# Folded dt weights behind the convolution, two B rows spread ahead of the deltas, one semaphore per weight: a Mamba and FP4 feed-forward block on eight cores

## Chip, cores, metric

One Trainium2 chip (trn2), all 8 cores, no data between them: each core gets 2 of the 16 sequences and the same weights. The metric is the device time of the slowest core, in microseconds, for one execution.

## Reference

```python
xn = layernorm(x)                                   # 16 x 256 x 128, D_INNER 256, 16 states
x_in, z = split(xn @ in_proj_w.T, 2)                # x_in and z: 256 channels each
x_in = silu(causal_conv(x_in, conv_w, 4 taps) + conv_b)
delta_in, B, C = split(x_in @ x_proj_w.T)           # 256, 16, 16
delta = softplus(delta_in @ dt_proj_w.T + dt_proj_b)
h = exp(delta * -exp(A_log)) * h + delta * B * x_in # per time step, 16 states a channel
y = sum_s(h * C) + D * x_in
mamba = (y * silu(z)) @ out_proj_w.T
hid = silu(fp4(xn) @ fp4(w_gate).T) * (fp4(xn) @ fp4(w_up).T)   # 352 hidden
out = x + mamba + fp4(hid) @ fp4(w_down).T          # fp4: blocks of 16, quantised and back
```

## The kernel before

Channels lie on partitions in two halves of 128; the 512 tokens of a core (2 sequences of 256) lie along the free axis. The 32 scans of 512 steps (2 halves, 16 states) run on VectorE as 8 groups of 4 states: `STEPS` is 8, group n has half n // 4. Each engine has one instruction stream, written out by hand in program order, and hands work on by semaphores; nothing is reordered across the lines.

**TensorE** (L721). It starts with matmuls on the identity, turns the dt weight (L783, after `delta_in` of 32, that is the x_proj weight and the dt weight), turns the in_proj weight (L785, after `conv_in` of 32, so the weight and the convolution's columns), and turns the normalised tokens into `xnT` (L794). Since no nonlinearity stands between x_proj and dt_proj, their product is folded into one 256 x 256 weight in `dA_ps[0]`: four products `delta_weights(kb, c)` (L787), three of them ahead of the x product (L804) and the fourth behind the turned taps (L806). Small weights and out_proj are turned into `dA_ps[1]` (L810 to L815). Then come the convolution of half 0 (L817), the product that gives B and C rows (L823), the two delta products (L827) and four matmuls that spread the B rows of states 0 to 3 over all partitions (L831). In the group loop (L906), `turn_states` turns the scanned states, `sum_states` sums them with C, `turn_down` turns w_down in group 1, and `keep_warm` runs four matmuls whose result nobody reads in groups 1 to 3.

**ScalarE** (L321) evicts the turned weights, scales the taps, applies both SiLUs of the convolution (L387, L390), copies the B and C rows (L394), applies the softplus twice (L396, L398), and then for each scan one exponential (L339) with copies of turned states between (L346). `move_down` (L401) copies the turned w_down at the end of group 2.

**VectorE** (L462) normalises, convolves half 1 (L506 to L512), quantises with GpSimd, multiplies the first state group's inputs (`first_dbx`, L548), scans (L564), and quantises the hidden values between scans (`exponent` is L231, `step_up` L234, `step_off` L235).

**GpSimd** (L660) forms the other groups' scan inputs from the B rows (L697), two instructions a group; behind those of group 3 it waits for `turned_down` (L707) before it scales the hidden values (`by_rcp`, L230), because both use the same buffer.

**SyncE** (L270) issues the transfers; as soon as the B and C rows are copied it writes them to DRAM and reads each back as broadcast rows `b_rows` (L289).

A line of a helper is what the profile prints: the turns of L767 and the products of L773 serve many callers.

Of the kernel before, what the change touches and what calls it, by code (L numbers as in the profile page):

```python
# [50 lines left out]
def mamba_ffn_program(nc, x, in_proj_w, conv_w, conv_b, x_proj_w, dt_proj_w, dt_proj_b, A_log, D,  # L51
# [11 lines left out]
    with ExitStack() as ctx:  # L63
# [29 lines left out]
        small_T = sb("small_T", [P, 4 * STATES + 3 * HALVES + DI])  # L93
# [4 lines left out]
        woT = small_T[:, 4 * STATES + 3 * HALVES:].rearrange("p (c n) -> p c n", c=HALVES)  # L98
# [46 lines left out]
        delta_in = sem("delta_in")  # L145
# [100 lines left out]
        def gate_bank(t):  # L246
            return (turn_ps[0], turn_ps[1], misc_ps[0], misc_ps[1])[t]

        def up_bank(t):
            return (turn_ps[0], turn_ps[1], misc_ps[0], misc_ps[1])[t]  # L250
# [9 lines left out]
        def b_bank(s):  # L260
            return (*y_ps, *misc_ps)[s]
# [8 lines left out]
        def _(sp):  # L270
            sp.dma_start(x_sb[:, :, :], x_t).then_inc(x_loaded, 16)
            sp.dma_start(xp_nat[:, :, :], x_proj_w[0:DI, :].rearrange("(c p) k -> p c k", p=P)).then_inc(delta_in, 16)
            sp.dma_start(in_nat[:, :, :], in_proj_w.rearrange("(c p) k -> p c k", p=P)).then_inc(conv_in, 16)
# [47 lines left out]
        def _(act):  # L321
            act.preload_act_table_set("natural_log_exp_and_others")
            act.dma_start(dtw_nat[:, :, :], dt_proj_w.rearrange("(c p) k -> p c k", p=P)).then_inc(delta_in, 16)
# [35 lines left out]
            act.wait_ge(conv_in, 32)  # L359
# [34 lines left out]
            act.copy(bc_copies[:, :], y_ps[0][:, :]).then_inc(moved["bc"], 1)  # L394
            act.wait_ge(made["delta"], 1)
# [5 lines left out]
            def move_down():  # L401
# [60 lines left out]
        def _(dve):  # L462
# [40 lines left out]
            dve.wait_ge(made["x"], 1)  # L503
            tap = lambda k: conv_col[:, 1, k:k + 1]
# [96 lines left out]
            for n in range(STEPS):  # L601
                for j in range(SG):
                    if n == 0 and j == 0:
                        for s in range(SG - 1):
                            first_dbx(s)
                        dve.wait_ge(dbx_first, 2)
# [114 lines left out]
        def _(pe):  # L721
# [60 lines left out]
            pe.wait_ge(delta_in, 32)  # L782
# [192 lines left out]
```

## Time and profile before

| | |
|---|---|
| median of 3 runs | 89.82 us (89.74 to 89.87) |
| the profiled execution | 89.64 us |
| its span, slowest core (core 3) | 87.9 us |
| spans of the cores | 84.1 to 87.9 us |
| busy on core 3: TensorE, VectorE, ScalarE, GpSimd | 72.1, 72.9, 58.0, 57.2 us |

The span runs from the first to the last instruction of a core; the execution has some time around it. Busy shares are averages over stages with different limits, so they don't tell what a stage waits for. The weight turns, the convolution and the deltas fill the first 26 us or so; from there to about 80 us the scans run.

### The profile page before, as it was taken

The numbers are of one execution on the slowest core, as the hardware profiler recorded it, in microseconds if no ns is written. First come the engines' busy times: TensorE is split into PE (matmuls) and PEld (weight loads), VectorE is DVE, ScalarE is ACT, GpSimd is POOL, SyncE is SP. The second block draws the span as 40 slices with busy tenths as digits, with TensorE's granted clock in tenths as the row PEclk, the third lists the DMA queues.
The fourth block names the chain that finished last, engine by engine and source line by source line (L and its number), as shares of the span: only waits on it lengthen the run. The fifth ranks groups of instructions, "written<-read, shape, count | busy, mean of one in ns | idle before, by whom it ended". The sixth has DMA issues, their size and how long they took to land.

```text
span 87.9 us, 1533 instructions; the slowest of 8 cores (84.1 to 87.9 us)
## 1 busy us (share of the span) xinstructions
PE 72.1 (82%) x585; PEld 49.1 (56%) x585; DVE 72.9 (83%) x101; ACT 58.0 (66%) x103; POOL 57.2 (65%) x35
## 2 busy tenths in 40 slices
PE   3945899999998999871999990499499997998970
PEld 2304575533424456661885840486089996996860
DVE  0006994999969999999999889999998949999950
ACT  5002761989369999987689960668399999874000
POOL 6700008231991299499399999999999999945000
PEclk9999999999999999998589999999999999999999
DMA  0989960000158759954996000075000000000004
GB/s 7 176 255 244 340 265 0 0 0 0 30 54 162 267 121 233 240 133 160 380 403 246 24 0 0 0 257 220 0 7 0 0 0 0 7 0 0 0 0 119
DMA packets 6258, 9.56 MB, mean 109 GB/s; under 512 B 1510, under 2 KB 4556, under 8 KB 6124
## 3 DMA queue, kind: packets, MB, share of 16 engines
q1 hardware_dynamic: 5980, 9.22, 34.4%
q10 hardware_dynamic: 272, 0.26, 1.3%
q8 instruction: 4, 0.07, 0.3%
q14 instruction: 2, 0.02, 0.1%
HBM read 8.07 MB, written 1.41 MB: 108 GB/s over the span
## 4 chain that ended last, share of the span: by engine, by line
DMA 30%; DVE 20%; PE 14%; ACT 12%; issue 12%; SPq 6%; POOL 3%; POOLq 0%
DMA b_rows<-bc_rows_dram 15%; DVE hs L564 11%; DMA x_sb<-in_L_attn_x 7%; DMA c_diag_dram<-bc_copies 7%; PE misc_ps L773 5%; ACT dA_ps L339 4%; ACT hT L346 3%; PE dA_ps L789 3%; POOL fp_quotients L230 3%; DVE dbx L580 2%; SPq L291 2%; SPq L302 2%; DMA bc_rows_dram<-bc_copies 2%; PE misc_ps L883 2%; DVE fp_quotients L234 2%
## 5 line engine op out<-in xcount | busy, mean ns | idle before, releaser
L697 POOL TENSOR_TENSOR dbx<-u,b_rows 128x1024 f32<-128x1024 f32 x14 | 36.3, 2619 | 6.3 <-DMA b_rows<-bc_rows_dram 4.9
L564 DVE TENSOR_TENSOR_SCAN hs<-dA_ps,dbx 128x512 f32<-128x512 f32 x30 | 34.8, 1204 | 1.4 <-ACT dA_ps L339 1.4
L339 ACT ACTIVATE dA_ps<-dt,A_col 128x510 f32<-128x510 f32 x30 | 20.7, 700 | 7.7 <-DVE hs L564 7.5
L733 PE MATMUL turn_ps<-ident,hs 128*128 128x128 f32 x112 | 16.9, 296 | 8.1 <-DVE hs L564 7.7
L733 PEld LDWEIGHTS turn_ps<-ident,hs 128*128 128x128 f32 x112 | 14.4, 197 | 12.1 <-DVE hs L564 10.4
L346 ACT COPY hT<-turn_ps 128x512 f32<-128x512 f32 x28 | 15.3, 599 | 1.9 <-PE turn_ps L733 1.5
L230 POOL TENSOR_TENSOR fp_quotients<-fp_values,ffn_scale 128x1120 f32<-128x1120 f32 x1 | 2.1, 2096 | 9.8 <-DVE ffn_scale L228 9.8
L756 PE MATMUL y_ps<-hT,c_diag 128*32 128x128 f32 x224 | 8.0, 291 | 0.0
L756 PEld LDWEIGHTS y_ps<-hT,c_diag 128*32 128x32 f32 x224 | 6.5, 145 | 1.1 <-issue 0.5
L466 DVE BATCH_NORM_STATS2 stats<-x_sb 128x6 f32<-128x128 f32 x4 | 0.9, 280 | 6.9 <-DMA x_sb<-in_L_attn_x 6.9
L762 PE MATMUL misc_ps<-ident 128*128 128x512 f32 x12 | 5.7, 601 | 0.0
L237 POOL TENSOR_TENSOR fp_quotients<-fp_quotients,ffn_scale 128x384 f32<-128x384 f32 (+1 forms) x3 | 3.3, 1096 | 3.3 <-DVE fp_quotients L235 3.3
L779 PE MATMUL misc_ps<-ident 128*128 128x512 f32 x4 | 3.8, 1101 | 1.5 <-POOL ident L663 1.5
L231 DVE TENSOR_SCALAR fp_steps<-fp_quotients 128x1120 int32<-128x1120 int32 (+1 forms) x2 | 4.2, 2076 | 0.8 <-POOL fp_quotients L230 0.8
L351 ACT ACTIVATE rstd<-meanvar 128x4 f32<-128x4 f32 x1 | 0.2, 205 | 6.2 <-DVE meanvar L469 6.2
L235 DVE SCALAR_TENSOR_TENSOR fp_quotients<-fp_steps,fp_quotients 128x384 f32<-128x384 f32 (+2 forms) x3 | 3.7, 1230 | 0.0
L773 PE MATMUL misc_ps<-xnT,convT 128*128 128x512 f32 x8 | 3.6, 592 | 0.0
L773 PE MATMUL misc_ps<-xnT,inT 128*128 128x512 f32 x6 | 3.2, 642 | 0.3 <-DVE dbx L553 0.3
L789 PE MATMUL dA_ps<-dtwT,xp_nat 128*128 128x256 f32 x8 | 3.4, 571 | 0.0
L580 DVE TENSOR_TENSOR dbx<-hs,b_rows 128x512 f32<-128x512 f32 x4 | 3.3, 867 | 0.0
L878 PE MATMUL misc_ps<-downT,hqT 128*128 128x128 f32 (+1 forms) x24 | 3.0, 274 | 0.0
L767 PE MATMUL turn_ps<-ident,dtw_nat 128*128 128x128 f32 x4 | 1.1, 435 | 2.3 <-DMA xp_nat<-in_L_attn_x_proj_w 2.3
(142 smaller groups left out, 130.5 us busy)
## 6 DMA issues: line engine op xcount, KB each, us to landing
b_rows<-bc_rows_dram SPq DMA_DIRECT2D x10, 512.0 KB, 8.8
c_diag_dram<-c_diag SPq DMA_DIRECT2D x1, 1024.0 KB, 4.8
c_diag<-c_diag_dram SPq DMA_DIRECT2D x1, 768.0 KB, 12.4
x_sb<-in_L_attn_x SPq DMA_DIRECT2D x1, 256.0 KB, 6.2
dtw_nat<-in_L_attn_dt_proj_w ACTq DMA_DIRECT2D x1, 256.0 KB, 5.2
xp_nat<-in_L_attn_x_proj_w SPq DMA_DIRECT2D x1, 256.0 KB, 6.3
in_nat<-in_L_attn_in_proj_w SPq DMA_DIRECT2D x1, 256.0 KB, 5.3
c_diag<-c_diag_dram SPq DMA_DIRECT2D x1, 256.0 KB, 6.8
```

Of the source, the lines that this page charges most:

```text
L230: by_rcp = lambda eng, sc, src, q: eng.tensor_tensor(blk(q), blk(src), wide(sc, 2), ALU.mult)
L231: exponent = lambda eng, q, stp: eng.tensor_scalar(stp.bitcast(I32), q.bitcast(I32), EXP_BITS, STEP_BITS, ALU.bitwise_and, ALU.bitwise_or)
L339: act.activation(cols(dA_bank(m)[:, :]), cols(dt[:, half, :]), ACT.Exp, scale=A_col[:, half, s:s + 1]).then_inc(exp_done, 1)
L346: act.copy(hT[:, n % 2, 4 * q:4 * q + 4, :].rearrange("p o d -> p (o d)"), turn_ps[q % 2][:, :]).then_inc(hT_moved, 1)
L564: dve.tensor_tensor_scan(out=hs[n % 3][:, TOK * j:TOK * j + TOK], data0=dA_bank(m)[:, :], data1=dbx[n % 3][:, j, :], initial=0.0, op0=ALU. ...
L580: dve.tensor_tensor(prod[:, j, :], hs[(STEPS - 1) % 3][:, TOK * j:TOK * j + TOK], c_rows[:, j, :], ALU.mult).then_inc(multiplied, 1)
L697: pool.tensor_tensor(dbx[n % 3][:, 2 * p:2 * p + 2, :], u[:, half, :].unsqueeze(1).broadcast_to([P, 2, TOK]), b_rows[:, SG * sg + 2 * p:SG ...
L733: last = pe.transpose(turn_ps[q % 2][:, o * P:o * P + P], cols[:, 4 * q + o, :], ident[:, :])
L756: last = pe.matmul(y, lhsT=by_off(c_diag[:, sg, :])[:, off, :], rhs=hT[:, n % 2, off, :], start=False, stop=(n in (NSG - 1, STEPS - 2) and ...
L762: pe.matmul(bank_in[:, :], lhsT=ident[:, :], rhs=ident[:, :].unsqueeze(1).broadcast_to([P, TILES, P]), start=True, stop=True)
L773: last = pe.matmul(ps, lhsT=l, rhs=r, start=(k == 0), stop=(k == len(lhs) - 1))
L789: return pe.matmul(dA_ps[0][:, DI * kb:DI * kb + DI], lhsT=xp_nat[:, c, kb * P:kb * P + P], rhs=dtwT[:, c, :], start=(c == 0), stop=(c == 1))
```

## The change

Products that folded the dt weight ahead of the convolution stand behind it, except the first: one between the convolution and the B/C product, two behind the B/C product. The spread of B rows of states 0 and 1 stands ahead of the delta products, those of states 2 and 3 behind; the banks that hold spread rows, z and the gate and up products change with it, and z of half 1 is made first. The copy of the folded weight and the D diagonal on ScalarE come behind the B/C copy. out_proj has a bank and a tile of its own: it is turned in group 1, after w_down, and copied with it. The identity matmuls of `keep_warm` write the bank of w_down instead of `misc_ps[1]` and so stand ahead of `turn_down` (and of `start_y(1)`). Each weight's transfer has its own semaphore.

```diff
-        small_T = sb("small_T", [P, 4 * STATES + 3 * HALVES + DI])
+        small_T = sb("small_T", [P, 4 * STATES + 3 * HALVES])
-        woT = small_T[:, 4 * STATES + 3 * HALVES:].rearrange("p (c n) -> p c n", c=HALVES)
+        woT = sb("woT", [P, HALVES, P])
-        delta_in = sem("delta_in")
+        in_in = sem("in_in")
+        xp_in = sem("xp_in")
+        dtw_in = sem("dtw_in")
+        turned_wo = sem("turned_wo")
+        moved_wo = sem("moved_wo")
...
         def gate_bank(t):
-            return (turn_ps[0], turn_ps[1], misc_ps[0], misc_ps[1])[t]
+            return (turn_ps[0], turn_ps[1], misc_ps[1], misc_ps[0])[t]
...
         def b_bank(s):
-            return (*y_ps, *misc_ps)[s]
+            return (y_ps[0], misc_ps[1], y_ps[1], misc_ps[0])[s]
...
         @block.scalar
-            act.copy(small_T[:, :], dA_ps[1][:, 0:4 * STATES + 3 * HALVES + DI]).then_inc(moved_small, 1)
-            act.wait_ge(turned_delta, 1)
-            act.copy(deltaT[:, :, :].rearrange("p c e -> p (c e)"), dA_ps[0][:, :]).then_inc(moved_deltaT, 1)
+            act.copy(small_T[:, :], dA_ps[1][:, 0:4 * STATES + 3 * HALVES]).then_inc(moved_small, 1)
             act.wait_ge(moved_small, 1)
-            for d in range(HALVES):
-                last = act.activation(D_diag[:, d, :], ident[:, :], ACT.Copy, scale=D_col[:, d:d + 1])
-            last.then_inc(D_ready, 1)
             act.wait_ge(conv_step, TAPS)
...
             act.copy(bc_copies[:, :], y_ps[0][:, :]).then_inc(moved["bc"], 1)
+            act.wait_ge(turned_delta, 1)
+            act.copy(deltaT[:, :, :].rearrange("p c e -> p (c e)"), dA_ps[0][:, :]).then_inc(moved_deltaT, 1)
+            for d in range(HALVES):
+                last = act.activation(D_diag[:, d, :], ident[:, :], ACT.Copy, scale=D_col[:, d:d + 1])
+            last.then_inc(D_ready, 1)
             act.wait_ge(made["delta"], 1)
...
                 last.then_inc(moved_down, 1)
+                act.wait_ge(turned_wo, 1)
+                act.copy(woT[:, :, :].rearrange("p c n -> p (c n)"), misc_ps[1][:, 0:DI]).then_inc(moved_wo, 1)
...
-                for e in range(HALVES):
-                    act.wait_ge(made["z"], e + 1)
+                for i, e in enumerate((1, 0)):
+                    act.wait_ge(made["z"], i + 1)
...
         @block.tensor
-            pe.wait_ge(delta_in, 32)
+            pe.wait_ge(dtw_in, 16)
             turn(turn_ps[1], [dtw_nat[:, e, c * P:c * P + P] for c in range(2) for e in range(2)]).then_inc(turned_dtw, 1)
-            pe.wait_ge(conv_in, 32)
+            pe.wait_ge(in_in, 16)
             turn(y_ps[1], [in_nat[:, c, :] for c in (1, 2, 3)]).then_inc(turned_in, 1)
...
             pe.wait_ge(moved_dtw, 1)
-            for kb, c in ((0, 0), (0, 1), (1, 0)):
-                delta_weights(kb, c)
+            pe.wait_ge(xp_in, 16)
+            delta_weights(0, 0)
...
             turn(y_ps[0], [tap_nat[:, k, :] for k in range(TAPS)]).then_inc(turned_taps, 1)
-            delta_weights(1, 1).then_inc(turned_delta, 1)
...
-            for d in range(HALVES):
-                at = 4 * STATES + 3 * HALVES + d * P
-                last = pe.transpose(dA_ps[1][:, at:at + P], wo_nat[:, d * P:d * P + P], ident[:, :])
-            last.then_inc(turned_small, 1)
             pe.wait_ge(moved_taps, 1)
             product(misc_ps[0][:, :], [convT[:, k, :] for k in range(TAPS)],
                     [xnT[:, :, k:k + SEQ] for k in range(TAPS)]).then_inc(made["x"], 1)
+            delta_weights(0, 1)
...
             last.then_inc(made["bc"], 1)
+            delta_weights(1, 0)
+            delta_weights(1, 1).then_inc(turned_delta, 1)
...
+            pe.wait_ge(moved["bc"], 1)
+            b_over(0)
+            pe.wait_ge(conv_step, TAPS)
+            b_over(1)
             pe.wait_ge(moved_deltaT, 1)
             for half, ps in enumerate((y_ps[1], misc_ps[0])):
                 product(ps[:, :], [deltaT[:, k, half * P:half * P + P] for k in range(HALVES)],
                         [x_in[:, k, :] for k in range(HALVES)]).then_inc(made["delta"], 1)
-            for s in range(SG):
...
+            pe.wait_ge(dt_done, 1)
+            b_over(2)
+            pe.wait_ge(dt_done, 2)
+            b_over(3)
...
                 last.then_inc(turned_down, 1)
+                pe.wait_ge(hid_done, TILES)
+                turn(misc_ps[1], [wo_nat[:, d * P:d * P + P] for d in range(HALVES)]).then_inc(turned_wo, 1)
...
-            for half in range(HALVES):
-                pe.wait_ge(dbx_first, 3 + half)
+            for half in (1, 0):
+                pe.wait_ge(dbx_first, (4, 2)[half])
...
                 if n == 0:
                     start_y(0)
+                if 1 <= n <= 3:
+                    if n == 2:
+                        pe.wait_ge(moved_down, 1)
+                    keep_warm(y_ps[1])
                 if n == 1:
                     turn_down()
                 if n == 3:
                     start_y(1)
-                if 1 <= n <= 3:
-                    if n == 2:
-                        pe.wait_ge(moved_down, 1)
-                    keep_warm(misc_ps[1])
```

`b_over(s)` is the body of the loop over states at L831 to L835, unchanged. VectorE waits for the convolution's columns by itself (`conv_in` of 16) before L506, and for `dbx_first` of 3 instead of 2 before it clears columns of both y banks (L606).

## Rows read from the trace of the kernel before

**Rows 1.** List of cores: span and mean granted TensorE clock
```profile
core 1: 87.1 us, clock 0.937
core 3: 87.9 us, clock 0.981
```

**Rows 2.** Chain of waits of core 1, front: start us, us, what
```profile
11.79 2.56 PE dA_ps L789 x6
14.36 1.11 PE misc_ps L773 x2
15.47 0.44 PE y_ps L767 x4
15.90 0.43 PE dA_ps L789 x2
...
16.99 3.44 PE misc_ps L773 x8
20.42 1.91 PE y_ps L823 x4
22.33 1.72 PE y_ps L773 x4
24.05 1.72 PE misc_ps L773 x4
25.76 1.11 PE y_ps L834 x4
```

**Rows 3.** Stretches of core 1: length, TensorE busy, granted clock, DMA
```profile
14.10:14.70 0.60, 0.60 (x2) 0.50 0.00 0
14.70:16.80 2.10, 2.10 (x13) 0.99 0.00 0
...
42.00:45.40 3.40, 3.06 (x32) 0.51 0.94 388
```

**Rows 4.** Timeline of core 1, 46 to 53 us: start, us, instruction, idle before
```profile
46.83 0.49 PE L848 MATMUL y_ps<-ident,fp_quotients 128*128 128x128 f32 x3
...
47.16 1.88 PE L762 MATMUL misc_ps<-ident 128*128 128x512 f32 x4
47.47 2.59 POOL L230 TENSOR_TENSOR fp_quotients<-fp_values,qh_scale 128x1408 f32<-128x1408 f32 x1 [0.82 <-PE y_ps L848]
47.54 0.61 ACT L404 COPY downT<-y_ps 128x128 f32<-128x128 f32 x3
...
50.02 2.40 POOL L697 TENSOR_TENSOR dbx<-u,b_rows 128x1024 f32<-128x1024 f32 x1
...
51.01 2.17 DVE L231 TENSOR_SCALAR fp_steps<-fp_quotients 128x1408 int32<-128x1408 int32 x1
```

**Rows 5.** Timeline of core 1, 14 to 26 us
```profile
14.39 2.10 POOL L230 TENSOR_TENSOR fp_quotients<-fp_values,ffn_scale 128x1120 f32<-128x1120 f32 x1 [10.61 <-DVE ffn_scale L228]
...
16.17 0.35 DVE L226 TENSOR_SCALAR qx_scale<-qx_scale 128x32 f32<-128x32 f32 x1
...
17.84 0.37 ACT L377 COPY bcT<-dA_ps 128x256 f32<-128x256 f32 x1
...
18.04 0.74 DVE L511 SCALAR_TENSOR_TENSOR conv_x<-misc_ps,conv_col,conv_x 128x506 f32<-128x506 f32 x1
...
18.43 0.60 ACT L381 COPY deltaT<-dA_ps 128x512 f32<-128x512 f32 x1
...
25.80 0.69 ACT L398 ACTIVATE dt<-misc_ps,small_T 128x512 f32<-128x512 f32 x1 [1.03 <-PE misc_ps L773]
```

**Rows 6.** Timeline of core 4, TensorE: the turn of the in weight
```profile
9.80 0.90 PE L767 MATMUL y_ps<-ident,in_nat 128*128 128x128 f32 x3 [2.79 <-DMA conv_col<-in_L_attn_conv_w]
```

**Rows 7.** Timeline of core 3, GpSimd and TensorE, 43 to 51 us
```profile
43.56 4.71 POOL L697 TENSOR_TENSOR dbx<-u,b_rows 128x1024 f32<-128x1024 f32 x2 [1.38 <-DVE hs L564]
...
45.85 0.49 PE L848 MATMUL y_ps<-ident,fp_quotients 128*128 128x128 f32 x3
...
48.23 2.60 POOL L230 TENSOR_TENSOR fp_quotients<-fp_values,qh_scale 128x1408 f32<-128x1408 f32 x1
```

More of the change, by code:

```diff
@@ L246, in gate_bank @@
         def gate_bank(t):
-            return (turn_ps[0], turn_ps[1], misc_ps[0], misc_ps[1])[t]
+            return (turn_ps[0], turn_ps[1], misc_ps[1], misc_ps[0])[t]
         def up_bank(t):
-            return (turn_ps[0], turn_ps[1], misc_ps[0], misc_ps[1])[t]
+            return (turn_ps[0], turn_ps[1], misc_ps[1], misc_ps[0])[t]
         def hq_bank(c):
@@ L271, in _ @@
             sp.dma_start(x_sb[:, :, :], x_t).then_inc(x_loaded, 16)
-            sp.dma_start(xp_nat[:, :, :], x_proj_w[0:DI, :].rearrange("(c p) k -> p c k", p=P)).then_inc(delta_in, 16)
-            sp.dma_start(in_nat[:, :, :], in_proj_w.rearrange("(c p) k -> p c k", p=P)).then_inc(conv_in, 16)
+            sp.dma_start(xp_nat[:, :, :], x_proj_w[0:DI, :].rearrange("(c p) k -> p c k", p=P)).then_inc(xp_in, 16)
+            sp.dma_start(in_nat[:, :, :], in_proj_w.rearrange("(c p) k -> p c k", p=P)).then_inc(in_in, 16)
             sp.dma_start(conv_col[:, :, :], conv_w.rearrange("(c p) o k -> p c (o k)", p=P)).then_inc(conv_in, 16)
@@ L322, in _ @@
             act.preload_act_table_set("natural_log_exp_and_others")
-            act.dma_start(dtw_nat[:, :, :], dt_proj_w.rearrange("(c p) k -> p c k", p=P)).then_inc(delta_in, 16)
+            act.dma_start(dtw_nat[:, :, :], dt_proj_w.rearrange("(c p) k -> p c k", p=P)).then_inc(dtw_in, 16)
             def expo(n, j):
@@ L358, in _ @@
             act.copy(inT[:, :], y_ps[1][:, 0:3 * P]).then_inc(moved_in, 1)
-            act.wait_ge(conv_in, 32)
+            act.wait_ge(in_in, 16)
+            act.wait_ge(conv_in, 16)
             for k in range(TAPS):
@@ L503, in _ @@
             dve.wait_ge(made["x"], 1)
+            dve.wait_ge(conv_in, 16)
             tap = lambda k: conv_col[:, 1, k:k + 1]
@@ L605, in _ @@
                             first_dbx(s)
-                        dve.wait_ge(dbx_first, 2)
+                        dve.wait_ge(dbx_first, 3)
                         for half in range(HALVES):
@@ L810, in _ @@
                 pe.transpose(dA_ps[1][:, 32 * c:32 * c + 32], xp_bc_nat[:, c * P:c * P + P], ident[0:32, 0:32])
-            pe.transpose(dA_ps[1][:, 4 * STATES:4 * STATES + 3 * HALVES], cols_nat[:, :], ident[0:3 * HALVES, 0:3 * HALVES])
-            for d in range(HALVES):
-                at = 4 * STATES + 3 * HALVES + d * P
-                last = pe.transpose(dA_ps[1][:, at:at + P], wo_nat[:, d * P:d * P + P], ident[:, :])
-            last.then_inc(turned_small, 1)
+            pe.transpose(dA_ps[1][:, 4 * STATES:4 * STATES + 3 * HALVES], cols_nat[:, :], ident[0:3 * HALVES, 0:3 * HALVES]
+                         ).then_inc(turned_small, 1)
             pe.wait_ge(moved_taps, 1)
@@ L825, in _, with b_over @@
             last.then_inc(made["bc"], 1)
+            delta_weights(1, 0)
+            delta_weights(1, 1).then_inc(turned_delta, 1)
+            def b_over(s):
+                rows = slice(2 * STATES * s, 2 * STATES * (s + 1))
+                pe.matmul(b_bank(s)[:, :], lhsT=ident[rows, 2 * STATES * s + s:2 * STATES * s + s + 1].broadcast_to([2 * STATES, P]),
+                          rhs=bc_copies[rows, :], start=True, stop=True).then_inc(b_made, 1)
+            pe.wait_ge(moved["bc"], 1)
+            b_over(0)
+            pe.wait_ge(conv_step, TAPS)
+            b_over(1)
             pe.wait_ge(moved_deltaT, 1)
@@ L829, in _ @@
                         [x_in[:, k, :] for k in range(HALVES)]).then_inc(made["delta"], 1)
-            for s in range(SG):
-                pe.wait_ge(*((moved["bc"], 1), (dt_done, 1), (dt_done, 2), (conv_step, TAPS))[s])
-                rows = slice(2 * STATES * s, 2 * STATES * (s + 1))
-                pe.matmul(b_bank(s)[:, :], lhsT=ident[rows, 2 * STATES * s + s:2 * STATES * s + s + 1].broadcast_to([2 * STATES, P]),
-                          rhs=bc_copies[rows, :], start=True, stop=True).then_inc(b_made, 1)
+            pe.wait_ge(dt_done, 1)
+            b_over(2)
+            pe.wait_ge(dt_done, 2)
+            b_over(3)
             def turn_gate_up(m):
@@ L940, in _ @@
                     pe.wait_ge(gated, 1)
+                    pe.wait_ge(moved_wo, 1)
                     out_mamba(yg[:, 0, :], woT[:, 0, :], (0, 1))
```

## Prediction, made before the changed kernel ran

> **What bounds the kernel now.** The list of cores comes first: the program ends with its slowest core, core 3 at 87.9 us, with core 1 at 87.1 behind it [rows 1]. The profiled execution took 89.64 us, so 1.7 us lie around the span; the median of the three runs, 89.82, is 0.2 above it. Core 3 is late for a reason of its own (below), so I work the sum out on core 1, whose chain of waits is made of just what the change moves.
>
> The chain is read next, from the front. From 11.79 to 25.77 it is TensorE alone, matmul behind matmul: three folded products, the x product, the turned taps, the fourth folded product, the small turns, the convolution, the B/C product and the two delta products [rows 2]. The first three folded products take 2.56 us, 0.85 each; the fourth takes 0.43. The granted clock says why: 0.50 (1.2 GHz) up to 14.7 us, full (2.4 GHz) behind it [rows 3]. So work that stands ahead of 14.7 costs double.
>
> Then the timeline of the fourth state group's start, 46 to 53 us. GpSimd's large quantising product (L230) sat idle 0.82 us for TensorE's turn of w_down (L848); right behind that turn stand four keep-warm matmuls (L762) for which nobody waits; ScalarE copies the turned weight (L404) and only then issues the exponentials of group 3 [rows 4]. VectorE's L231 needs L230: it starts at 51.01, takes 2.17 us and ends at 53.18, 0.76 behind the end of GpSimd's first state product (50.02 plus 2.40). From there VectorE works almost without a gap to the end. Two places set the time, then: the TensorE chain of the front, and the moment at which w_down has been turned.
>
> **The front, part by part.** Core 1, from the end of the xn transposes at 11.79 [rows 2]. One folded product instead of three: to 12.64. The x product is two of the matmuls of which four take 1.72 at full clock, so 0.86, and 1.72 at half: to 14.36, the moment at which it starts today, because the clock is still low. The taps (0.44 at full clock) straddle the rise of the clock: to about 15.0, instead of 15.90. Today the ScalarE copy of the taps is covered by the fourth folded product (0.43) and the small and output-weight turns; now only some 0.3 us of small turns are left (of the 0.66 from 16.33 to 16.99), TensorE waits some 0.4 for the copy, and the convolution starts at about 15.65 instead of 16.99 (1.34 earlier) and ends at 19.09.
>
> What was taken out comes back behind it. The second folded product (0.43 at full clock) stands between convolution and B/C product: 19.52. The B/C product takes 1.9 less the wait in it: to 21.35, instead of 22.33. Here VectorE limits the gain: its small L226 ended at 16.52, just behind GpSimd's L230 (14.39 plus 2.10), and although x comes 1.1 earlier, L226 will again wait for that end, so the last tap step (18.04 plus 0.74) and the SiLU behind it don't move [rows 5]. Next the last two folded products, 0.86: 22.2. Then the two spread B rows, which today stand behind the deltas: 1.11 with the drain, 0.85 taken, as for two products of this width: 23.05. The deltaT copy, 0.60 on ScalarE [rows 5], is now queued behind the table load and the B/C copy, and runs beside the spreads; without that cover it would cost 0.6. The two delta products, 3.44: 26.5, against 25.77 today. The second softplus waits for exactly that (1.03 us idle [rows 5]), and table load, exponentials, SiLUs and the gate products follow it in ScalarE's order. So the front loses 0.72; of this I take 0.65, since z for half 1 may now start one delta earlier and VectorE no longer waits for the first spread row.
>
> Bounds of this term: were the clock full from the start, the SiLU of half 0 would still wait for the VectorE chain, and the B/C product would end at 21.1, a loss of 0.4. Were the clock low into the convolution, half of its 3.44 us would be paid twice: a loss of 2.4. I take 0.65, as the row of the clock has the rise at 14.7 under nearly the same load.
>
> What this moves beside the path: the B/C rows leave for DRAM about 0.9 earlier, so GpSimd's first state products start earlier; on core 1 they aren't what L230 waits for. Splitting the semaphores lets the dt and in weights be turned sooner; TensorE then only waits for xn. On cores where the turn of the in weight waited for the convolution's columns (core 4: 2.79 us idle, most of it before xn was there [rows 6]) it is a gain, an estimated 0.5 to 1 us; core 1 isn't one of them. Fewer columns in the small copy save 0.1 to 0.2 on ScalarE off the path. The D diagonal is needed only by group 0's y; no cost.
>
> **The middle.** keep_warm now stands ahead of the turn of w_down (both use y_ps[1]). Four matmuls of 0.43 are 1.71 us (1.88 with the drain [rows 4]) put in front of turned_down. L230 follows that semaphore by program order, so it starts 1.71 later, and with it the two state products behind it on GpSimd. ScalarE waits at L404 as well, 1.5 longer than now, and then adds the copy of woT (nearest row: the 256-column copy, 0.37 [rows 5]; 0.3 of it counts when it follows another). Queued behind this wait are the exponentials of group 3 and, through them, VectorE's scans: they come about 1.8 later. Of the two, L230 decides: L231 ends 0.76 behind the end of the first state product after L230, whatever VectorE does meanwhile. Cost 1.71.
>
> The row shows an L231 of 2.17 us that ends with a GpSimd product. The Trainium skill (SBUF — State Buffer, section "Who interferes with whom") has it that VectorE in a two-port mode and GpSimd lock each other out for a whole instruction, and the one that issues first wins. The trace agrees (0.76 behind that end). Without the lock the scans' 1.83 would count and the sum be 0.1 higher.
>
> No row shows anything that gives the 1.71 back: VectorE is near full from L231 on. Bounds: nothing, if L230 isn't what waits (core 3), to 1.83.
>
> **Sum.** Core 1: 87.1 + 0.65 + 1.71 = 89.5. Core 3 today waits for B rows, not for w_down: L848 starts at 45.85 and would release L230 0.64 later, as on core 1, at 46.5, while L230 starts at 48.23, right behind the two products of group 3, whose 1.38 us of idle time are put down to scans that were long done, so to a b_rows transfer [rows 7]. That slack of 1.74 covers the 1.71, so core 3 gains only the front's loss: 87.9 + 0.65 = 88.5. Slowest is then core 1 at 89.5, with 1.7 around it 91.2 in a profiled execution; with part of the 0.2 between that and the median, **91.3 us**.
>
> **Rivals.**
> *Only the front counts.* If the slowest core is of core 3's kind, late B rows hide the keep-warm matmuls: 89.64 + 0.65 = 90.3. For it: core 3 is the slowest today. Against it: the change sends the rows earlier. Chance 0.18.
>
> *The front wins.* If B rows hold L230 on the slowest core and the delta chain is not later than now, the earlier B/C rows (0.9 us) reach L230: 89.64 - 0.9 = 88.7. Place: L230's release. It decides when turned_down comes before GpSimd's third state pair has ended, which asks for TensorE to be through its turns 1.7 earlier. For it: cores that waited for the convolution's columns start sooner. Against: the lock of L226, and the 0.82 idle at L230. Chance 0.14.
>
> *Nothing moves.* Slack and loss cancel, within 0.2% (about what a measurement of this kernel can tell from no change): 89.8. Chance 0.06.
>
> *The clock stays low.* The weights are turned sooner, TensorE then stands idle until xn, and two folded products of early load are gone; the row at 42.0 to 45.4 has 0.51 after TensorE had stood idle [rows 3]. If a quarter to a half of the convolution runs at 1.2 GHz, 0.9 to 1.7 us come on top, in the middle 92.6. Chance 0.12. The Trainium skill (TensorE: Matmul & The Clock Gate, section "What's actually happening") calls the half rate the default that activity releases, a rule against removing early work; the rows agree.
>
> **How the numbers follow.** Forecast as summed: 0.50, between 90.7 and 91.9. Slower by over 0.2%: 0.50 + 0.18 + 0.12 = 0.80; same 0.06; faster 0.14. The range reaches below the case of the front alone (90.0 with that term at its bound of 0.4, 0.3 less for what the early weight turns give other cores) and to the middle of the low clock: 89.7 to 92.7.
>
> **What would show it.** Right: L230 of 1408 columns idle for L848, with keep_warm just before it; ScalarE idle before L404; the second softplus later relative to xnT than today's 14 us; the convolution earlier relative to it. Wrong: L230 released by a b_rows transfer on the slowest core; the x product in 1.0 us, so the clock was up; no idle VectorE before group 3's first scan.

## The result, and the profile after

| | before | after |
|---|---|---|
| median, same chip | 89.78 us (6 runs) | 94.36 us (6 runs, 92.24 to 97.72) |
| ratio | 1 | 1.0338, 95% interval 1.0264 to 1.0411 |
| profiled execution | 89.64 us | 93.67 us |
| its span, slowest core | 87.9 us (core 3) | 91.9 us (core 3) |

The kernel became slower by 3.4%; on the 89.82 us shown before that is 92.9 us, where 91.3 (89.7 to 92.7) was forecast. The executions in which a die ran disturbed are left out of the ratio; those that count took 92.24, 92.53 (a seventh, not in the median) and 93.06 us.

The list of cores, span and mean granted clock (answers [rows 1]):

```profile
core 1: 88.8 us, clock 0.962
...
core 3: 91.9 us, clock 0.907
...
core 6: 91.2 us, clock 0.906
```

Core 3 and core 6 have the lowest clock and are the last; core 1 lies only 1.6 us above its span of before.

The timeline of core 1 in the front (start us, us, instruction, idle before it; answers [rows 2, 5]):

```profile
11.11 1.06 PE L797 MATMUL dA_ps<-dtwT,xp_nat 128*128 128x256 f32 x2
...
11.99 2.08 PE L781 MATMUL misc_ps<-xnT,inT 128*128 128x512 f32 x2
...
13.86 1.06 PE L775 MATMUL y_ps<-ident,tap_nat 128*128 128x128 f32 x4
...
15.59 3.70 PE L781 MATMUL misc_ps<-xnT,convT 128*128 128x512 f32 x8 [0.26 <-ACT convT L378]
...
19.56 1.88 PE L828 MATMUL y_ps<-x_in,bcT 128*128 128x512 f32 x4
...
20.04 1.28 ACT L391 ACT_TABLE_LOAD   x1
...
21.28 1.03 PE L797 MATMUL dA_ps<-dtwT,xp_nat 128*128 128x256 f32 x4
...
21.48 0.59 ACT L394 COPY bc_copies<-y_ps 128x512 f32<-128x512 f32 x1 [0.16 <-PE y_ps L828]
...
22.24 0.69 PE L836 MATMUL y_ps<-bc_copies,ident 32*128 32x512 f32 x1
...
22.34 0.58 ACT L396 COPY deltaT<-dA_ps 128x512 f32<-128x512 f32 x1 [0.28 <-PE dA_ps L797]
...
23.30 1.98 PE L781 MATMUL y_ps<-x_in,deltaT 128*128 128x512 f32 x4
...
25.11 1.88 PE L781 MATMUL misc_ps<-x_in,deltaT 128*128 128x512 f32 x4
...
27.03 0.69 ACT L403 ACTIVATE dt<-misc_ps,small_T 128x512 f32<-128x512 f32 x1 [1.03 <-PE misc_ps L781]
```

Read it from the end. The second softplus (27.03) waits for the second delta product, the deltas start at 23.30, and ahead of them stand the lines that matter: the last two folded products (21.28), the B/C copy (21.48), the spread rows (22.24) and the deltaT copy (22.34). ScalarE's table load (20.04) is over at 21.32; the B/C copy waits 0.16 us more, for the B/C product. Before, deltaT was copied at 18.43 and the deltas started at 22.17 on the same core, while the table load was still running. From the first folded product to the second softplus it is 11.11 to 27.03, 15.92 us, against 11.59 to 25.80, 14.21, before: 1.71 us more. The convolution starts 4.48 us after that first product instead of 5.23 (0.75 earlier); from its start to the second softplus it is 11.44 us instead of 8.98 (2.46 more).

The granted clock, stretches of core 1 and then of core 3 (PE busy, weight loads, VectorE, ScalarE, GpSimd, clock, DMA; answers [rows 3]):

```profile
14.70:15.30 0.60, 0.60 (x5) 0.39 (x3) 0.60 (x2) 0.34 (x1) 0.60 (x1) 0.50 0.00 0
15.30:16.80 1.50, 1.24 (x4) 0.67 (x4) 1.50 (x3) 1.48 (x2) 0.71 (x1) 0.98 0.00 0
```

```profile
14.60:19.10 4.50, 4.24 (x9) 2.04 (x9) 4.50 (x9) 3.08 (x5) 2.08 (x2) 0.50 0.00 0
19.10:29.00 9.90, 9.90 (x28) 4.40 (x27) 6.01 (x11) 4.79 (x8) 4.46 (x4) 1.00 0.27 82
```

On core 1 the clock is at 0.50 (1.2 GHz) until 15.3, 0.6 us later than before; counted from the first folded product the rise comes after 4.2 us instead of 3.1. On core 3 it stays there until 19, so the whole convolution ran at half rate, in 5.50 us instead of 3.70:

```profile
15.39 5.50 PE L781 MATMUL misc_ps<-xnT,convT 128*128 128x512 f32 x8 [0.26 <-ACT convT L378]
```

The timeline of core 1 in the middle (answers [rows 4]):

```profile
46.71 1.88 PE L770 MATMUL y_ps<-ident 128*128 128x512 f32 x4
...
48.43 0.49 PE L864 MATMUL y_ps<-ident,fp_quotients 128*128 128x128 f32 x3
...
48.96 0.59 ACT L409 COPY downT<-y_ps 128x128 f32<-128x128 f32 x3 [0.41 <-PE y_ps L864]
49.07 2.60 POOL L234 TENSOR_TENSOR fp_quotients<-fp_values,qh_scale 128x1408 f32<-128x1408 f32 x1 [1.96 <-PE y_ps L864]
49.44 0.39 ACT L412 COPY woT<-misc_ps 128x256 f32<-128x256 f32 x1
```

Here the keep-warm matmuls stand ahead of the turn of w_down, GpSimd's quantising product starts 0.64 behind that turn, having sat idle 1.96 us for it, and ScalarE waits and then copies woT for 0.39. On core 3 the slack of [rows 7] is gone: GpSimd was through with group 3 at 46.90 and then stood idle 5.30 us for the turn.

```profile
42.20 4.70 POOL L705 TENSOR_TENSOR dbx<-u,b_rows 128x1024 f32<-128x1024 f32 x2 [1.90 <-DMA b_rows<-bc_rows_dram]
52.20 2.61 POOL L234 TENSOR_TENSOR fp_quotients<-fp_values,qh_scale 128x1408 f32<-128x1408 f32 x1 [5.30 <-PE y_ps L864]
```

On core 4 the turn of the in weight no longer waits for the convolution's columns [rows 6], but for the in weight itself: 6.4 us of idle time in sum, 3.04 ahead of the matmuls and 3.35 ahead of their weight loads. It starts at 9.11 instead of 9.80; that the semaphore did this, and not an earlier transfer, isn't shown (idle of those who wait, us and times):

```profile
  DMA in_nat<-in_L_attn_in_proj_w: 6.4, 2
```

### The profile page after: what moved, and what is told of

Same layout as the page of the kernel before. It is cut to its first block, busy times and chain, and to the rows that moved or that the text cites. A ratio compares the mean times of both kernels' runs of the same rounds, so it can differ in the third digit from the quotient of the medians.

```text
span 91.9 us, 1539 instructions; the slowest of 8 cores (88.0 to 91.9 us)
## 1 busy us (share of the span) xinstructions
PE 76.4 (83%) x585; PEld 51.2 (56%) x585; DVE 72.4 (79%) x101; ACT 58.3 (63%) x104; POOL 56.8 (62%) x35
## 4 chain that ended last, share of the span: by engine, by line
PE 35%; DVE 25%; ACT 18%; issue 10%; DMA 8%; SPq 1%
DVE hs L572 16%; PE misc_ps L781 13%; DMA in_nat<-in_L_attn_in_proj_w 8%; ACT dA_ps L343 5%; PE turn_ps L741 4%; ACT hT L350 3%; PE dA_ps L797 2%; DVE dbx L588 2%; DVE fp_steps L235 2%; PE y_ps L781 2%; PE y_ps L764 2%; PE y_ps L775 2%; PE y_ps L770 2%; PE y_ps L828 2%; PE misc_ps L901 2%
## 5 line engine op out<-in xcount | busy, mean ns | idle before, releaser
L741 PE MATMUL turn_ps<-ident,hs 128*128 128x128 f32 x112 | 17.5, 305 | 6.6 <-DVE hs L572 5.7
L350 ACT COPY hT<-turn_ps 128x512 f32<-128x512 f32 x28 | 15.3, 595 | 1.9 <-PE turn_ps L741 1.5
L764 PE MATMUL y_ps<-hT,c_diag 128*32 128x128 f32 x224 | 9.0, 314 | 0.0
L234 POOL TENSOR_TENSOR fp_quotients<-fp_values,ffn_scale 128x1120 f32<-128x1120 f32 x1 | 2.1, 2095 | 9.8 <-DVE ffn_scale L232 9.8
L764 PEld LDWEIGHTS y_ps<-hT,c_diag 128*32 128x32 f32 x224 | 7.2, 149 | 1.1 <-ACT hT L350 0.3
L234 POOL TENSOR_TENSOR fp_quotients<-fp_values,qh_scale 128x1408 f32<-128x1408 f32 x1 | 2.6, 2607 | 5.3 <-PE y_ps L864 5.3
L781 PE MATMUL misc_ps<-xnT,convT 128*128 128x512 f32 x8 | 5.5, 852 | 0.3 <-ACT convT L378 0.3
L770 PE MATMUL y_ps<-ident 128*128 128x512 f32 x12 | 5.6, 593 | 0.0
L787 PE MATMUL misc_ps<-ident 128*128 128x512 f32 x4 | 3.8, 1101 | 1.5 <-POOL ident L671 1.5
L781 PE MATMUL misc_ps<-xnT,inT 128*128 128x512 f32 x6 | 4.0, 775 | 0.0
L781 PEld LDWEIGHTS misc_ps<-xnT,convT 128*128 128x128 f32 x8 | 2.1, 281 | 2.9 <-issue 2.5
L235 DVE TENSOR_SCALAR fp_steps<-fp_quotients 128x1120 int32<-128x1120 int32 (+1 forms) x2 | 3.2, 1590 | 0.0
```

The lines of the kernel that those rows point to most:

```text
L234: by_rcp = lambda eng, sc, src, q: eng.tensor_tensor(blk(q), blk(src), wide(sc, 2), ALU.mult)
L235: exponent = lambda eng, q, stp: eng.tensor_scalar(stp.bitcast(I32), q.bitcast(I32), EXP_BITS, STEP_BITS, ALU.bitwise_and, ALU.bitwise_or)
L350: act.copy(hT[:, n % 2, 4 * q:4 * q + 4, :].rearrange("p o d -> p (o d)"), turn_ps[q % 2][:, :]).then_inc(hT_moved, 1)
L741: last = pe.transpose(turn_ps[q % 2][:, o * P:o * P + P], cols[:, 4 * q + o, :], ident[:, :])
L764: last = pe.matmul(y, lhsT=by_off(c_diag[:, sg, :])[:, off, :], rhs=hT[:, n % 2, off, :], start=False, stop=(n in (NSG - 1, STEPS - 2) and ...
L770: pe.matmul(bank_in[:, :], lhsT=ident[:, :], rhs=ident[:, :].unsqueeze(1).broadcast_to([P, TILES, P]), start=True, stop=True)
```

## The experiments

Two stretches carry the readings below: on each core, from the convolution's start to the second softplus ("front", 8.98 us on all eight cores before, 11.44 to 11.72 after where the convolution took 3.7 us), and from scan 8 to scan 14 ("middle"). Before, the middle was 8.9 us on cores whose clock stayed up there, 9.8 to 10.0 where a stretch of low clock fell into it, and 11.5 on core 3, where group 3's products came late; after, it is 10.2 on three cores and 11.7 on the five with a low stretch. All else is alike: from the second softplus to scan 4 it is 11.13 us in every kernel here, and scans 14 to 31 take 27.5. Intervals are 95%.

**1. The middle alone.** The kernel before, with the keep-warm matmuls (two in the program, of which each is two rows of the profile) ahead of the turn:

```diff
                 if n == 1:
+                    keep_warm(y_ps[1])
                     turn_down()
...
-                if 1 <= n <= 3:
+                if 2 <= n <= 3:
```

> The kernel before with one part of the change alone: in group 1 the four keep-warm matmuls stand ahead of the turn of w_down, in the bank of w_down; front, out_proj and everything else are as before. Theory A (two orders cost, and the clock on top): L230 of the hidden values starts about 1.7 us later behind L848 on most cores, group 3's first scan waits about 1.5 us for its exponential, and the kernel is 1.5 to 2.0 us slower than before (91.0 to 91.5). Theory B (the group-3 wait comes from out_proj's turn and copy, which stand before the exponentials): at most 0.3 us slower. Theory C (all of the loss is TensorE's clock, set by the front's lack of early work): no more than 0.3 us slower, since the front is untouched.

Measured: ratio 1.0127 (1.003 to 1.0225), so about 1.1 us where theory A had 1.5 to 2.0 and the two others at most 0.3. The front stays at 8.98. The middle becomes 10.2 us on the cores whose clock stayed up and 11.5 to 11.7 on the others, as in the changed kernel. Core 3:

```profile
44.78 1.88 PE L762 MATMUL y_ps<-ident 128*128 128x512 f32 x4
...
47.13 2.60 POOL L230 TENSOR_TENSOR fp_quotients<-fp_values,qh_scale 128x1408 f32<-128x1408 f32 x1 [0.76 <-PE y_ps L848]
```

The order of [rows 4] is turned round: the quantising product sat idle 0.76 for the turn, which came behind the keep-warm matmuls. So this term is 1.25 us at full clock (10.18 less 8.93) and 1.5 to 1.8 with a low stretch. It is less at full clock because L230 had slack there: on core 4 before, the turn would have released it at 45.5, and it started at 45.97, when VectorE's scale (L627) was ready.

**2. The front alone.** The changed kernel with turn_down first, one keep_warm behind it and out_proj's turn and copy behind that (woT is copied at the end of group 3):

```diff
+                if n == 1:
+                    turn_down()
+                    keep_warm(misc_ps[1])
+                    turn_wo()
-                if 1 <= n <= 3:
+                if 2 <= n <= 3:
                     if n == 2:
                         pe.wait_ge(moved_down, 1)
                     keep_warm(y_ps[1])
-                if n == 1:
-                    turn_down()
```

> The changed kernel with that part undone: in group 1 w_down is turned first, then the keep-warm matmuls run in the other bank, then out_proj is turned; its copy on ScalarE comes one group later. Theory A: ScalarE no longer waits 1.5 us at the copy of w_down, L230 starts 1.7 us earlier, and 1.7 to 2.2 us of the loss go (changed kernel minus that), leaving 1.0 to 1.5 us above the kernel before for the front. Theory B: the copy of out_proj is out of the way, so 0.3 us go. Theory C: nothing goes.

Measured: 1.0108 (0.9968 to 1.0248), from two executions, so the time alone doesn't tell this kernel from the one before. The middle is back at 8.92 us, and 9.95 to 10.0 with a low stretch. Core 1:

```profile
46.61 0.49 PE L868 MATMUL y_ps<-ident,fp_quotients 128*128 128x128 f32 x3
...
47.69 2.59 POOL L234 TENSOR_TENSOR fp_quotients<-fp_values,qh_scale 128x1408 f32<-128x1408 f32 x1 [1.57 <-DVE qh_scale L639]
...
52.00 1.39 DVE L235 TENSOR_SCALAR fp_steps<-fp_quotients 128x1408 int32<-128x1408 int32 x1
```

The quantising product doesn't wait for the turn any more. `exponent` (L235) takes 1.39 us instead of 2.06 only because it starts later within GpSimd's state product (50.24 to 52.63): it ends 0.76 behind that product, as in [rows 4]. The front is not back: 11.44 to 12.01. The two losses can be taken back apart, as the sum had them.

**3. A higher clock ahead of the convolution.** The changed kernel with two matmuls of 512 columns on the identity between the turns of the dt weight and the in weight:

```diff
+            for _ in range(2):
+                pe.matmul(misc_ps[0][:, :], lhsT=ident[:, :], rhs=ident[:, :].unsqueeze(1).broadcast_to([P, TILES, P]),
+                          start=True, stop=True)
             pe.wait_ge(in_in, 16)
```

> The changed kernel with two more identity matmuls (results unused) between the turn of the dt weight and the turn of the in weight, where TensorE stands idle for 2 to 3 us. Theory C, and A's part on the clock: the granted clock is full by the convolution on every core, the convolution's eight matmuls take 3.7 us everywhere (5.5 on the two cores where it ran at half clock), and the kernel is 1 to 2 us faster than the changed one. If only the order counts (theory A without the clock): within 0.3 us of the changed kernel, or slower by what the fill delays the in weight.

Measured: 1.0304 (1.0203 to 1.0404), so hardly better than the change. Yet the clock was up: the convolution took 3.7 us on all cores and started 3.4 to 3.6 us after the first folded product on seven cores. Core 4, whose convolution is among the earliest:

```profile
13.38 3.70 PE L781 MATMUL misc_ps<-xnT,convT 128*128 128x512 f32 x8 [0.39 <-ACT convT L378]
...
14.30 1.64 DVE L230 TENSOR_SCALAR qx_scale<-qx_scale 128x32 f32<-128x32 f32 x1
...
18.30 0.72 ACT L387 ACTIVATE x_in<-conv_x,small_T 128x512 f32<-128x512 f32 x1 [3.17 <-DVE conv_x L519]
...
21.16 0.59 ACT L394 COPY bc_copies<-y_ps 128x512 f32<-128x512 f32 x1 [0.26 <-PE y_ps L831]
```

The convolution ends at 17.08, and on this core nobody can use that. VectorE's small L230 took 1.64 us beside GpSimd's product (0.35 in [rows 5]), the last tap step came behind it, ScalarE's first SiLU waited 3.17 us for it, and the B/C copy ended at 21.75. The VectorE chain, named in the prediction as the bound of the gain [rows 5], holds it. The other cores say the same: from the first row statistics to the second softplus it is 19.5 us on each of cores 1, 3, 5 and 6, whether the convolution started at 13.95 or at 15.21; in the changed kernel it was 19.7 to 19.8 on cores 1, 5 and 7.

**4. The folded products' place.** The changed kernel with all folded products, the deltaT copy and the D diagonal back ahead of the convolution:

```diff
-            delta_weights(0, 0)
+            for kb, c in ((0, 0), (0, 1), (1, 0)):
+                delta_weights(kb, c)
...
+            delta_weights(1, 1).then_inc(turned_delta, 1)
...
-            delta_weights(0, 1)
...
-            delta_weights(1, 0)
-            delta_weights(1, 1).then_inc(turned_delta, 1)
```

> The changed kernel with the four folded products, the copy of the folded weight and the D diagonal back in their old places; the two spread rows still stand ahead of the deltas, and the middle is as changed. Theory A: from the end of the xn transposes to the second softplus the front takes about 14.9 us (14.0 before, plus 0.85 to 1.06 for the spread rows) instead of 15.7 or, with a slow convolution, 18; the kernel is 0.8 to 1.5 us faster than the changed one. Theory C: with the early work back the clock rises before the convolution on all cores, 1.5 to 2 us faster on the slowest. If the folded products' place doesn't matter: within 0.3 us.

Measured: 1.0301 (1.0202 to 1.04); the front 11.17 us on six cores and 11.4 on the other two, with no folded product left in it. The 0.8 us or more that theories A and C put on the products did not come back: while the pair stands ahead of the deltas, the products' place costs 0.3.

**5 and 6. The spread pair's place.** The middle back as in 2 and the folded products back as in 4; in 6 the pair stands behind the delta products too, the only difference of the two kernels:

```diff
-            pe.wait_ge(moved["bc"], 1)
-            b_over(0)
-            pe.wait_ge(conv_step, TAPS)
-            b_over(1)
             pe.wait_ge(moved_deltaT, 1)
             for half, ps in enumerate((y_ps[1], misc_ps[0])):
...
+            pe.wait_ge(moved["bc"], 1)
+            b_over(0)
+            pe.wait_ge(conv_step, TAPS)
+            b_over(1)
             pe.wait_ge(dt_done, 1)
```

> The changed kernel with the keep-warm matmuls and out_proj's turn back behind the turn of w_down, and with the folded products, the deltaT copy and the D diagonal back ahead of the convolution; the two spread B rows still stand ahead of the delta products. Theory A (in the front it is the spread pair's place that costs: TensorE waits there for ScalarE's softplus table load and the B/C copy): from the start of the convolution to the second softplus 11.1 to 11.3 us as in the run with the folded products ahead, where before it was 8.98; 90.5 to 91.5 us. Rival B (in the front the folded products behind the convolution cost): 9 to 9.9 us for that stretch, 89.2 to 89.8 us.

> As the run before it, and the two spread B rows of states 0 and 1 also stand behind the delta products again, so that of the change only the semaphores, the banks and the later out_proj are left. Theory A: the stretch from the start of the convolution to the second softplus falls back to 8.9 to 9.1 us and the time to 89.0 to 89.8 us, so the difference to the run with the pair ahead is 1.5 to 2.2 us. Rival B: the pair costs only its own 1.06 us of TensorE, the difference is 0.8 to 1.1 us. Rival C (the banks or the semaphores cost): the time stays over 90 us with the stretch at 9.0.

Measured, on the same chip against the same runs of the kernel before: 1.0192 (1.0132 to 1.0251) with the pair ahead, 0.9959 (0.9919 to 0.9999) with it behind. The front is 11.17 us on five cores of the first (11.5, 12.2 and 16.2 on the others, the last with the clock low from 20.43 to 27.26) and 9.08 on seven of the second (9.19 on the eighth). On core 3 the convolution starts at the same 15.38 in both. The pair ahead:

```profile
15.38 3.70 PE L785 MATMUL misc_ps<-xnT,convT 128*128 128x512 f32 x8
...
19.82 1.28 ACT L396 ACT_TABLE_LOAD   x1
...
21.12 0.59 ACT L399 COPY bc_copies<-y_ps 128x512 f32<-128x512 f32 x1
...
21.76 0.69 PE L838 MATMUL y_ps<-bc_copies,ident 32*128 32x512 f32 x1 [0.77 <-ACT bc_copies L399]
...
22.81 1.98 PE L785 MATMUL y_ps<-x_in,deltaT 128*128 128x512 f32 x4
...
26.55 0.69 ACT L403 ACTIVATE dt<-misc_ps,small_T 128x512 f32<-128x512 f32 x1 [1.03 <-PE misc_ps L785]
```

The pair behind:

```profile
18.96 2.02 PE L833 MATMUL y_ps<-x_in,bcT 128*128 128x512 f32 x4
...
19.83 1.28 ACT L396 ACT_TABLE_LOAD   x1
...
20.82 1.88 PE L785 MATMUL y_ps<-x_in,deltaT 128*128 128x512 f32 x4
...
21.12 0.59 ACT L399 COPY bc_copies<-y_ps 128x512 f32<-128x512 f32 x1
...
24.46 0.69 ACT L403 ACTIVATE dt<-misc_ps,small_T 128x512 f32<-128x512 f32 x1 [1.03 <-PE misc_ps L785]
```

deltaT is copied by 17.62 in both (17.02 + 0.60), and the B/C copy starts at 21.12 in both. With the pair behind, the deltas run from 20.82, right behind the B/C product and beneath the copy. With it ahead they can't start before the copy has ended (21.71) and the pair has run (1.05): 22.81. That is 1.99 for the deltas and 2.09 for the softplus, and 2.3% of the time. Rival B of run 6, the pair's own 1.06 us, falls: the wait for the copy costs as much again as the matmuls. So does rival C, the banks and semaphores. The table load hardly matters: the B/C product ends at 20.98, so the copy could have started 0.1 us sooner without it.

**7. The folded products and their copy alone.** As the changed kernel with the middle back, and only the pair moved back as in 6:

> The changed kernel with the middle back, and only the spread pair moved back behind the delta products; the folded products and the deltaT copy stay behind the convolution. Theory A in its fuller form (the deltaT copy, queued behind the table load and the B/C copy on ScalarE, holds the deltas as well): the deltas still start only at the end of that copy, some 7.3 us behind the start of the convolution, so the stretch to the second softplus is 10.4 to 10.9 us instead of 11.4, and 90.0 to 90.8 us. Rival B (the pair alone holds the deltas): 9.3 to 9.6 us for the stretch, 89.3 to 89.8 us.

Measured: 1.009 (1.0037 to 1.0143); the front 11.13 us on five cores, so 0.31 less than with the pair ahead, where I expected 0.5 to 1.0. Core 0:

```profile
20.98 0.59 ACT L394 COPY bc_copies<-y_ps 128x512 f32<-128x512 f32 x1 [0.16 <-PE y_ps L832]
...
21.84 0.59 ACT L396 COPY deltaT<-dA_ps 128x512 f32<-128x512 f32 x1 [0.28 <-PE dA_ps L801]
...
22.48 1.99 PE L785 MATMUL y_ps<-x_in,deltaT 128*128 128x512 f32 x4 [0.68 <-ACT deltaT L396]
...
26.22 0.69 ACT L403 ACTIVATE dt<-misc_ps,small_T 128x512 f32<-128x512 f32 x1 [1.03 <-PE misc_ps L785]
```

The deltas now wait for the deltaT copy. ScalarE is through with the B/C copy at 21.57 and then stands idle 0.28 us for the last folded product (L801), so here it is the products behind the B/C product and the copy of their result that hold the deltas. What the copy's place in ScalarE's queue would cost with the products ahead wasn't tried. With runs 2, 5 and 6 this is a table of two by two (us, the value that most or the fastest cores share):

| | folded products and deltaT copy ahead of the convolution | behind it |
|---|---|---|
| pair behind the deltas | 9.08 | 11.13 |
| pair ahead of the deltas | 11.17 | 11.44 |

Either move alone costs 2.05 to 2.09, the second adds 0.3. Both keep the deltas from following the B/C product, and their waits overlap: in the changed kernel the last two folded products run while the pair would wait for the B/C copy, and the deltaT copy runs beside the pair.

**8. The same fill in the kernel before.** Two more matmuls ahead of the in weight's turn, as in 3:

> The kernel before with two more matmuls of 512 columns on the identity between the turns of the dt weight and of the in weight, so that TensorE has work while it waits for the in weight. If the clock of the front is what holds the deltas (rival), the folded products take 0.43 us instead of 0.85, the second softplus comes 1.0 to 1.7 us earlier after the xn transposes and the time falls to 88.0 to 88.5 us. If VectorE's convolution chain, locked against the GpSimd product beside it, and ScalarE's order behind it hold them (theory A), the softplus comes at most 0.5 us earlier: 88.8 to 89.5 us.

Measured: 1.0108 (1.0068 to 1.0148), slower; both theories missed. From the first folded product to the second softplus it is 12.7 to 12.8 us on six cores, against 13.2 to 14.9 before (14.2 on core 1), so the clock is worth something there. But TensorE runs in order, and the fill is itself in the way. Core 1:

```profile
8.33 3.12 PE L785 MATMUL misc_ps<-ident 128*128 128x512 f32 x4
...
11.88 0.78 PE L797 MATMUL turn_ps<-ident,xn 128*128 128x128 f32 x4
```

The fill, at half clock, holds the turn of the in weight to 11.24, and the tokens, which VectorE had normalised by 10.5, are turned behind it. From the first row statistics (7.01) to the second softplus (25.19) it is 18.18 us, against 18.04 before (7.76 to 25.80). On core 2, the slowest, the fill started late, behind a late x_proj weight: it ran from 10.07, held the turn of the in weight to 13.30, and the tokens, normalised by 10.53, were turned from 13.63.

**9. The turn of w_down the other way.** The kernel before, with `turn_down` at the end of group 0:

```diff
                 if n == 0:
                     start_y(0)
-                if n == 1:
                     turn_down()
```

> The kernel before with the turn of w_down moved the other way: to the end of group 0's turns, one group earlier, everything else as it was. If the release of GpSimd's large quantising product by that turn sets the middle (theory A), the product starts up to 0.8 us earlier on cores where it waited for the turn, as soon as GpSimd's products of group 3 and VectorE's scale are done, and the stretch from scan 8 to scan 14 goes from 9.8 to 10.0 us towards 8.9 on cores with a low clock in the middle; 88.6 to 89.4 us where the kernel before has 89.6. If transfers of B rows or the scans themselves set it (rival), the stretch stays where it was and the time within 0.2%.

Measured: 0.9963 (0.9916 to 1.0009). On six cores the middle is 8.9 to 9.3 us, as theory A says; on cores 0 and 1, which were the last, it is 10.6 and 11.1, as the rival says. Core 0:

```profile
39.09 0.55 PE L848 MATMUL y_ps<-ident,fp_quotients 128*128 128x128 f32 x3
...
42.78 4.70 POOL L697 TENSOR_TENSOR dbx<-u,b_rows 128x1024 f32<-128x1024 f32 x2 [1.77 <-DMA b_rows<-bc_rows_dram]
...
47.45 2.60 POOL L230 TENSOR_TENSOR fp_quotients<-fp_values,qh_scale 128x1408 f32<-128x1408 f32 x1
```

The turn is done at 39.6 and the product starts at 47.45 all the same, right behind the two state products of group 3, which a transfer of B rows had held until 42.78. Where the turn comes early, the B rows are next.

**10. Both gains.** Kernel 6 with the turn of 9:

> The kernel with the middle and the front back (semaphores, banks and the later out_proj are left of the change), with the turn of w_down in group 0 as well. If the two add, the time is 0.4% below the kernel before for the first and up to 0.8 us lower for the second: 88.2 to 89.2 us. If out_proj's turn and copy, which now stand behind group 1's and group 3's turns alone, take the gain back, it is 89.2 to 89.8 us.

Measured: 89.09 us median against 89.78, ratio 0.9926 (0.9867 to 0.9986): the lowest ratio of the study, though its interval overlaps those of runs 6 and 9. What it keeps of the change are the semaphores, the banks, the order of z and the out_proj turn in group 1.

**11. The changed kernel once more**, for the clock:

> The changed kernel itself, once more. In its first profile the convolution ran at half clock on cores 3 and 6 (5.5 us instead of 3.7). If that comes with the change's smaller load ahead of the convolution (rival: the clock stays low), again some cores show 5.5 us and a low clock up to 18 or 19 us; if it was an accident of that execution, none do. The front elsewhere: 11.4 to 11.7 us from the convolution's start to the second softplus, and the middle 10.2 us, 11.6 to 11.7 with a low clock there.

94.03 and 91.90 us. Again some convolutions ran at half clock, on cores 3, 4 and 5 this time (6.4, 5.5 and 6.4 us); front and middle are otherwise as expected. Core 4:

```profile
15.78 5.50 PE L781 MATMUL misc_ps<-xnT,convT 128*128 128x512 f32 x8 [0.26 <-ACT convT L378]
```

Over all profiles: with three of the folded products behind the convolution and no fill (the changed kernel twice, runs 2 and 7) the convolution took 5.5 us or more on 5 of 32 cores, all in the two profiles of the changed kernel; with them ahead (before and runs 1, 4 to 6, 8 to 10) on none of 64; with the fill of run 3 on none of 8.

## Why the prediction was right and wrong

**The sign and the two places were right.** Both terms are there, each shows without the other (runs 1 and 2), and each lies at the place that was read from the chain and the timeline.

**The middle, 1.71, was near.** Run 1 gives 1.25 us at full clock and 1.5 to 1.8 with a low stretch, and L230 (L234 after) follows the turn by the 0.64 that was used for core 3. L231 (L235 after) again ends 0.75 behind the state product, on core 3 at 55.83 + 2.06 against 54.76 + 2.38, as [rows 4] had it (0.76). Group 3's exponentials come later too, but they aren't what decides: on every core of all 13 profiles `exponent` ends 0.75 to 0.76 behind that state product and the next scan starts with its end, whether `exponent` started late and took 1.04 us (core 6 of run 10) or started early and took 3.06 (core 0 of run 9).

**The step that failed is the front term, 0.65.** It measured 1.71 on core 1, where the clock did come up ahead of the convolution. Two sizes were wrong. The convolution's start was to gain 1.34 and gained 0.75: the clock rose at 15.3, not at the 14.7 that the sum took over from the kernel before, so the taps ran at half clock throughout (13.86 to 14.85, 0.99 us where some 0.64 was put), and the x product took 0.15 longer, since its weight load, idle 0.54 us for the xnT copy, was no longer covered. And behind the convolution 2.06 was to come back (the rest of the same sum) and 2.46 did: from the last folded product to the deltas it took 1.15 us instead of the 0.85 put on the pair, and the deltas 0.10 more than before.

In the changed kernel the second part otherwise went as it was added up: TensorE ran the B/C product, the two folded products, the pair and the deltas one behind the other, and the deltaT copy ran beside the pair. But the terms don't cost singly, as a sum of them suggests. Run 4 stays at 11.17 us without any folded product in the front, because TensorE then waits for the B/C copy in their place (0.77 idle before the pair in run 5, whose front is the same); run 7 stays at 11.13 with the pair moved back. What the deltas lost is their cover: before, they followed the B/C product at once and ran beneath the B/C copy. Whoever had moved the folded products back by my sum would have gained about nothing (1.0301 against 1.0338).

**The baseline of the sum was wrong, too.** Core 3's slack was to spare it the middle term, so the sum stood on core 1, 0.8 us below the slowest. Late B rows fall on other cores in other executions (cores 0 and 1 in run 9), and the slowest of eight paid both terms: 1.0192 and 1.0127 alone, 1.0301 with both of them in run 4, 1.0338 for the whole change. From 91.3 to 92.9 the front adds 1.06 (1.71 less 0.65) and the baseline some 0.9 (89.82 less 88.9, core 1's 87.1 with the same 1.8 around it), and the middle takes back 0.4 to 0.6 (run 1: 1.1 us in the time, where 1.71 was put).

**The clock rival** (92.6, chance 0.12) was priced as one event. In the profiled executions it came on 2 and on 3 of 8 cores, at 1.8 us for the convolution (2.7 on two cores of run 11), and the slowest core sets the time; a chance that each core draws for itself had to be put for the eight. In the profiled execution it makes core 3 the last: against core 1 of before its span is 4.77 longer, of which -0.8 is an earlier start, -0.7 the earlier convolution, +1.8 its half rate, +2.5 the order behind it and +1.9 the middle. It isn't needed for the bulk of the ratio, though: runs 3 and 4, in whose profiles no convolution ran at half clock, are at 1.030. The rule of the Trainium skill that I had set beside it (TensorE: Matmul & The Clock Gate, section "What's actually happening": the half rate is the default, and activity releases the full one) agrees with the count of run 11, 5 of 32 cores against none of 64. Against it stands core 3, where TensorE was busy for 4.24 of 4.50 us of the convolution and the clock still stayed at half rate.

**The other rivals.** That the front wins is refuted by the front in every run with the change; that only the front counts, by run 1. The gain put on the semaphores isn't shown: on core 4 the in weight itself was late, and run 6, which keeps them with the banks and the later out_proj, is at 0.9959 (0.9919 to 0.9999).

## What to carry to other kernels

Before an instruction is moved ahead of another on an in-order engine, list what its own wait stands behind on the other engine's queue: here a spread of 1.06 us cost 2.1, because it waited for a copy beneath which the delta products had run. Two moves whose waits overlap cost little more than one of them, so undoing one alone shows almost nothing; test them two by two. And on several cores work the sum out for the slowest of them, with a per-core chance for what only some cores draw.

## What the runs showed that was not expected

The half-clock stretch can last through a convolution in which TensorE was busy almost throughout (4.24 of 4.50 us on core 3), and whether it does differs between cores that run the same program in the same execution. What decides it stays open: runs 2 and 7 have the same order up to the convolution, and none of their 16 cores shows it. In run 8 two fill matmuls (four rows of the profile) on an idle engine, 3.12 us on core 1, cost as much at the front as the full clock behind them gave back. And `exponent` ends 0.75 to 0.76 us behind the end of the GpSimd product beside it on every core of every profile, so starting it earlier gains nothing.
